# Two node pairs in each of 92 slots instead of four in 45, with finished edge rows parked in DRAM

### What does this kernel compute?

```python
q = (x @ Wq + bq).reshape(n, H, C)          # H = 8 heads, C = 32
k = (x @ Wk + bk).reshape(n, H, C)
v = (x @ Wv + bv).reshape(n, H, C)
e = (edge_attr @ We).reshape(-1, H, C)
kj = k[src] + e
alpha = jnp.einsum('ehc,ehc->eh', q[dst], kj) / jnp.sqrt(jnp.float32(C))
amax = jax.ops.segment_max(alpha, dst, num_segments=n)
ea = jnp.exp(alpha - amax[dst])
denom = jax.ops.segment_sum(ea, dst, num_segments=n)
alpha = ea / (denom[dst] + 1e-16)
msg = (v[src] + e) * alpha[:, :, None]
out = jax.ops.segment_sum(msg, dst, num_segments=n)
out = out.reshape(n, H * C) + (x @ Ws + bs)
x = _layernorm(x + out, axis=-1)
```

### What does the change do?

PER_SLOT goes from 4 to 2, so that node pairs last until slot 91 instead of slot 44. The first scatter moves from slot 48 to slot 95. The finished rows of tiles 0 to 78 (STASH) are written to a DRAM tensor `finished` by SyncE; from slot 95 on they are fetched into two buffers (RB) at four in five slots, and GpSimd scatters them from there, while the rows of tiles 79 to 195 are scattered straight from SBUF, one in a slot, with 6 buffers (RZ) instead of 36. 50 tiles instead of 42 have their rows gathered ahead: every second one from tile 96 instead of every third from tile 50. The separate q and z banks are used from tile 110 instead of tile 60 (BOTH). The flags that mark segment starts pass through two smaller buffers, since their place in SBUF is gone. The core of the diff:

```diff
@@ -41,21 +41,21 @@
 RSAME = 10
 RV = 8
 RMV = 3
-RZ = 36
+RZ, RB = 6, 2
 LAG = 8
 FLAG_STEPS = 7
 FRONT = 14
-PER_SLOT = 4
-SIGNALS = 12
-SCATTER_FROM = 48
-LATE = 11
+PER_SLOT = 2
+SCATTER_FROM = 95
 SLOTS_FIRST = 7
-FLAGS_FROM = 8
-MARKS_FROM = 40
-BOTH = 60
-AHEAD, AHEAD_FROM, AHEAD_STEP = 42, 50, 3
-
-assert RZ % SIGNALS == 0 and EDGE_GROUPS % FLAG_STEPS == 0 and ENTRIES % EB == 0 and EW <= P
+FLAGS_FROM = 2 * PER_SLOT
+MARKS_FROM = 10 * PER_SLOT
+BOTH = 110
+BACK_PACE = 4
+STASH = SCATTER_FROM - LAG - 8
+AHEAD, AHEAD_FROM, AHEAD_STEP = 50, 96, 2
+
+assert EDGE_GROUPS % FLAG_STEPS == 0 and ENTRIES % EB == 0 and EW <= P
 
@@ -85,6 +85,7 @@
 def build(nc, xt, xrows, et, slots, dst_row, flag_rows, cols, edge_ends, entry_cols, entry_row,
           wq, bq, wk, bk, wv, bv, we, ws, bs, out):
     bounds = nc.dram_tensor("bounds", [ENTRIES, D], F32)
+    finished = nc.dram_tensor("finished", [STASH, P, D], F32)
     ahead = nc.dram_tensor("ahead", [AHEAD, P, 2 * D], F32)
     with ExitStack() as ctx:
         def sb(name, shape, dt=F32):
@@ -132,9 +133,10 @@
         q = sb("q", [P, RQ, Q])
         same = sb("same", [P, RSAME, P], F32R)
         mv_part = [sb(f"mv_part{i}", [P, 2, D], F32R) for i in range(2)]
-        area = sb("area", [P, RV + RMV + 2 * EG + RZ, D])
+        area = sb("area", [P, RV + RMV + 2 * EG + RZ + RB, D])
         v, mv = area[:, 0:RV], area[:, RV:RV + RMV]
-        z_sb, zout = area[:, RV + RMV:RV + RMV + 2 * EG], area[:, RV + RMV + 2 * EG:]
+        z_sb, zout = area[:, RV + RMV:RV + RMV + 2 * EG], area[:, RV + RMV + 2 * EG:RV + RMV + 2 * EG + RZ]
+        back = area[:, RV + RMV + 2 * EG + RZ:]
         prod = sb("prod", [P, Q])
         alpha = [sb(f"alpha{p}", [P, EG * H]) for p in range(2)]
         run = sb("run", [EG * H, P])
@@ -325,9 +330,17 @@
 
             return sum((ahead_of(u) is None) == (ahead_of(t) is None) for u in range(t % RIN, t + 1, RIN))
 
-        def scattered_by(s):
-
-            return max(0, min(s - LAG - 7, (s - SCATTER_FROM + 1) * 5 // 4, TILES))
+
+
+        def stashed_at(r):
+            return len(range(r, STASH, RZ))
+
+        def uses(t):
+
+            return len(range(t % RZ, t + 1, RZ)) - (0 if t < STASH else stashed_at(t % RZ))
+
+        def back_by(s):
+            return max(0, min((s - SCATTER_FROM + 1) * BACK_PACE // 5, STASH))
 
         raw_weights = ((w_s, 0, w_y[:]), (w_kv, 0, w_raw[:, :, 0]), (w_kv, D, w_raw[:, :, 1]),
                        (w_e, 0, w_raw[:, :, 3]))
@@ -453,6 +466,16 @@
                 if 0 <= n < AHEAD:
                     sp.wait_ge(staged_in[n % 2], (n // 2 + 1) * 32)
                     sp.dma_start(ahead.ap()[n], staged[:, n % 2].rearrange("p i d -> p (i d)")).then_inc(staged_out[n % 2], 16)
+
+            def put_rows(t):
+                if 0 <= t < STASH:
+                    sp.wait_ge(rows_ready, t + 1)
+                    sp.dma_start(finished.ap()[t], zout[:, t % RZ, :]).then_inc(put[t % RZ], 16)
+
+            def fetch_rows(n):
+                sp.wait_ge(put[n % RZ], uses(n) * 16)
+                over(sp, put_out[n % RB], n // RB * 16)
+                sp.dma_start(back[:, n % RB, :], finished.ap()[n]).then_inc(fetched[n % RB], 16)
 
             def load_rows(t):
                 n = ahead_of(t)
@@ -489,6 +512,9 @@
                     p = pair_at(s, k)
                     if p is not None:
                         node_pair(p)
+                put_rows(s - LAG - 8)
+                for n in range(back_by(s + 1), back_by(s + 2)):
+                    fetch_rows(n)
                 store_staged(s - 1)
                 load_rows(s + RIN)
 
@@ -552,16 +580,25 @@
                 pool.wait_ge(vare_ready, g + 1)
                 nc.gpsimd.tensor_tensor(rstd2[g % 2][:], vare[:], half[:, 0:EG], ALU.pow).then_inc(rstd2_ready, 1)
 
+            def scatter_rows(t, rows, signal):
+                nc.gpsimd.indirect_dma_start(
+                    out=out, out_offset=bass.IndirectOffsetOnAxis(ap=where[:, t:t + 1], axis=0),
+                    in_=rows, in_offset=None, bounds_check=NP - 1, oob_is_err=False,
+                ).then_inc(signal, 16)
+
             def scatter(t):
-                if t == 0:
+                if not STASH <= t < TILES:
+                    return
+                if t == STASH:
                     for r in range(RY):
                         pool.wait_ge(stored[r], 16 * len(range(r, NODE_GROUPS, RY)))
                 pool.wait_ge(rows_ready, t + 1)
-                over(pool, scattered[t % SIGNALS], t // SIGNALS * 16)
-                nc.gpsimd.indirect_dma_start(
-                    out=out, out_offset=bass.IndirectOffsetOnAxis(ap=where[:, t:t + 1], axis=0),
-                    in_=zout[:, t % RZ, :], in_offset=None, bounds_check=NP - 1, oob_is_err=False,
-                ).then_inc(scattered[t % SIGNALS], 16)
+                over(pool, scattered[t % RZ], (uses(t) - 1) * 16)
+                scatter_rows(t, zout[:, t % RZ, :], scattered[t % RZ])
+
+            def scatter_back(n):
+                pool.wait_ge(fetched[n % RB], (n // RB + 1) * 16)
+                scatter_rows(n, back[:, n % RB, :], put_out[n % RB])
 
             def edge_slot(s):
                 if s == -2:
@@ -571,13 +608,11 @@
                 g = group_at(s, LAG + EG + 1)
                 if g is not None:
                     root(g)
-                p = pair_at(s - 1, 3)
-                if p is not None:
-                    node_pair(p)
                 gather(s + RIN)
-                for t in range(scattered_by(s - 1), scattered_by(s)):
-                    scatter(t)
-                for k in range(3):
+                scatter(s - LAG - 8)
+                for n in range(back_by(s - 1), back_by(s)):
+                    scatter_back(n)
+                for k in range(PER_SLOT):
                     p = pair_at(s, k)
                     if p is not None:
                         node_pair(p)
@@ -690,7 +725,7 @@
                 g, j = divmod(t, EG)
                 act.wait_ge(offset_ready, g + 1)
                 if t >= RZ:
-                    act.wait_ge(scattered[t % SIGNALS], ((t - RZ) // SIGNALS + 1) * 16)
+                    act.wait_ge((put if t - RZ < STASH else scattered)[t % RZ], uses(t - RZ) * 16)
                 nc.scalar.activation(zout[:, t % RZ, :], z_sb[:, t % (2 * EG), :], ACT.Identity,
                                      bias=offset[g % 2][:, j:j + 1],
                                      scale=rstd2[g % 2][:, j:j + 1]).then_inc(rows_ready, 1)
@@ -700,10 +735,8 @@
                 g = group_at(s, 5)
                 if g is not None:
                     weigh(g)
-                for at_slot, k in ((s - 1, 3), (s, 0)):
-                    p = pair_at(at_slot, k)
-                    if p is not None:
-                        node_pair(p)
+                if pair_at(s, 0) is not None:
+                    node_pair(pair_at(s, 0))
                 square_z(s - LAG - 1)
                 if s % 2 == 0:
                     high_e(s // 2 + 1)
@@ -718,8 +751,6 @@
                 if s == TAIL + 2:
                     act.wait_ge(t_below, 1)
                     nc.scalar.activation(erun, epk, ACT.Exp, scale=SCALE).then_inc(t_p, 1)
-                if pair_at(s, 2) is not None:
-                    node_pair(pair_at(s, 2))
 
             act.wait_ge(consts, 1)
             for p in range(FRONT):
@@ -1056,8 +1088,6 @@
                 if den_g is not None:
                     keep_den(den_g)
                 values(s - 1)
-                if pair_at(s - 1, 3) is not None:
-                    node_pair(pair_at(s - 1, 3))
                 if scan is not None:
                     maximum_after(scan)
                 if sums is not None:
@@ -1088,9 +1118,8 @@
                     mark_entries()
                 if 0 <= s - TAIL < 4:
                     entry_step(s - TAIL)
-                for k in (1, 2):
-                    if pair_at(s, k) is not None:
-                        node_pair(pair_at(s, k))
+                if pair_at(s, 1) is not None:
+                    node_pair(pair_at(s, 1))
 
             for p in range(FRONT):
                 node_pair(p)
@@ -1219,7 +1248,6 @@
                 aggregate(s - LAG)
                 pair(1)
                 project_kv(s)
-                pair(2)
                 project_q(s)
                 for work, first in ((turn_alpha, 4), (turn_weights, 6)):
                     g = group_at(s, first)
@@ -1227,7 +1255,6 @@
                         work(g)
                 if s == TAIL - 1:
                     pick_ends()
-                pair(3)
 
             for p in range(FRONT):
                 node_pair(p)
```

More of the change, by code:

```diff
@@ L165, in build @@
         flat = area[:].rearrange("p n d -> p (n d)")
-        late = flat[:, (RV + RMV + 2 * EG + LATE) * D:]
-        target_row = late[0:EG * H, 0:EDGE_GROUPS * P].bitcast(I32)
-        target = target_row.rearrange("p (g e) -> p g e", e=P)
+        late = flat[:, (RV + RMV) * D:]
```

(36 more changed lines are left out.)

### What does the profiler show before the change?

The page is one execution under the profiler, slowest core; times in us unless marked ns, Lnnn a source line. Parts: engine busy times, 40 slices in busy tenths (PEclk is TensorE's granted clock), DMA queues, the critical chain, the costliest instruction groups (busy, mean ns, idle before and its releaser), DMA issues. The chain is left out here.

```text
span 1418.4 us, 26960 instructions
## 1 busy us (share of the span) xinstructions
PE 1278.2 (90%) x7651; PEld 1134.3 (80%) x7651; DVE 1075.3 (76%) x3333; ACT 741.4 (52%) x2263; POOL 872.8 (62%) x748
## 2 busy tenths in 40 slices
PE   7799999999999999989888988989988889887884
PEld 6688888888888888878787887878877777776773
DVE  4788887877878778778876876877868767776773
ACT  3544555555555555556554554655555545544552
POOL 1466665666656665557765667567757656675744
PEclk9999999999999999999998999999999999999986
DMA  6899888788887885233233333334334332333311
GB/s 207 271 308 320 298 270 284 270 279 274 271 283 264 283 277 174 85 91 106 93 115 100 101 110 126 98 111 127 107 95 135 97 116 95 111 102 97 95 42 42
DMA packets 106716, 238.57 MB, mean 168 GB/s; under 512 B 24598, under 2 KB 39114, under 8 KB 106569
## 3 DMA queue, kind: packets, MB, share of 16 engines
q1 hardware_dynamic: 78152, 167.50, 34.9%
q0 software_dynamic: 28416, 69.35, 15.9%
HBM read 156.05 MB, written 88.78 MB: 173 GB/s over the span
## 5 line engine op out<-in xcount | busy, mean ns | idle before, releaser
L533 POOL DMA_INDIRECT rows_in<-xrows_dram,slot x308 | 374.7, 1216 | 85.0 <-issue 82.1
L1138 PE MATMUL bank<-w_y,xT 128*128 128x256 f32 x1568 | 372.6, 384 | 17.1 <-DVEq L753 8.7
L1158 PE MATMUL bank<-w_kv,sd 128*128 128x512 f32 x1176 | 333.7, 419 | 4.8 <-issue 4.8
L1138 PEld LDWEIGHTS bank<-w_y,xT 128*128 128x128 f32 x1568 | 288.2, 192 | 52.2 <-DVEq L753 8.7
L561 POOL DMA_INDIRECT out_dram<-area,where x196 | 225.7, 1151 | 68.3 <-issue 56.9
L1158 PEld LDWEIGHTS bank<-w_kv,sd 128*128 128x128 f32 x1176 | 224.4, 201 | 47.4 <-issue 8.8
L627 ACT ACTIVATE square<-y 128x256 f32<-128x256 f32 x392 | 160.4, 410 | 166.0 <-DVE var L834 95.2
L652 ACT COPY kv<-bank 128x512 f32<-128x512 f32 x196 | 113.3, 578 | 214.8 <-remote 144.6
L1158 PE MATMUL bank<-w_s,sd 128*128 128x256 f32 x1176 | 202.1, 308 | 13.5 <-issue 11.7
L637 ACT CAST sd<-bank 128x512 fp32r<-128x512 f32 x196 | 115.4, 589 | 151.9 <-PE bank L1150 86.1
L1158 PEld LDWEIGHTS bank<-w_e,e_part 128*128 128x128 f32 x1176 | 171.0, 193 | 26.2 <-issue 9.3
(11 more groups left out here) (123 smaller groups left out, 1821.4 us busy)
## 6 DMA issues: line engine op xcount, KB each, us to landing
xT<-xt_dram SPq DMA_DIRECT2D x98, 512.0 KB
out_dram<-y SPq DMA_DIRECT2D x98, 512.0 KB
eT<-et_dram SPq DMA_DIRECT2D x98, 256.0 KB
dst_all<-dst_row_dram SPq DMA_DIRECT2D x49, 256.0 KB
ahead<-rows_in SPq DMA_DIRECT2D x42, 256.0 KB
rows_in<-ahead SPq DMA_DIRECT2D x84, 128.0 KB
rows_in<-xrows_dram,slot POOLq DMA_INDIRECT x392
out_dram<-area,where POOLq DMA_INDIRECT x196
```

The costliest lines, as they stand in the source:

```text
L533: nc.gpsimd.indirect_dma_start(out=rows_in[:, t % RIN, i, :], out_offset=None, in_=xrows, in_offset=bass.IndirectOffsetOnAxis(ap=slot[:, t ...
L1138: ins = nc.tensor.matmul(node_bank(p)[:, i * D:(i + 1) * D], xT[:, u % RX, c, 2 * b + i, :], w_y[:, c, :], start=(c == 0), stop=(c == KC - 1))
L1158: ins = nc.tensor.matmul(to, rows[a][:, c * P:(c + 1) * P], weights[b][:, c, :], start=(first and n == 0), stop=(last and n == len(terms) ...
```

### What were the times without the change?

| | before |
|---|---|
| time, median of 3 runs (lowest to highest) | 1407.49 us (1404.36 to 1421.9) |
| the profiled execution: its time, its span | 1420.23 us, 1418.4 us |
| TensorE matmuls busy | 1278.2 us (90% of the span) |
| VectorE busy | 1075.3 us (76%) |
| GpSimd busy | 872.8 us (62%) |
| ScalarE busy | 741.4 us (52%) |
| DMA, mean over the span | 168 GB/s |

### What was predicted before the run?

TensorE alone was to bound slots with pairs, and the loop with VectorE those without. With 36 us given back and 7 us allowed against it, the forecast was 1378 us, range 1354 to 1405.

### Did it help?

The kernel now needs 1.1% less time.

The changed kernel takes 1398.32 us (median of 10 runs, 1386.88 to 1413.51) against 1411.59 us before (10 runs, 1404.36 to 1421.9). The ratio is 0.9889, 95% interval 0.9848 to 0.993: faster by 1.1%, about half of what was forecast. Ratios here are of means and leave out executions in a slower state, as the one of 1413.51 us. The profiled execution took 1393.59 us with a span of 1391.8 us.

What follows compares the result with a forecast made beforehand.

Steps and rivals of the forecast that it cites:

- The gain in the stretch with pairs: Over 94 slots with two pairs: 7.87 us a slot, 740 us against 776 before, giving back 36 us.
- loop with VectorE: Slots without pairs, 5.31 us each: TensorE waits for low parts of gathered rows and for scores; pairs should fill this idle time.
- The price behind the pairs: From slot 95: 1.8 scatters a slot at 1.15 us, GpSimd off the path; 7 us allowed for copies delaying SyncE's loads.
- The way in which it was to end slower: Last 100 slots: SyncE, held by returned blocks' scatters, brings edge rows late; 6.0 us not 5.31, 69 us back; slower 0.09.

### Why was the prediction half right?

**The main cause.** The change gains 42 us where the pairs lie and loses most of it again behind them, in the last 101 edge tiles (94 to 195), which have no pairs beside them. What those tiles cost is set by how many indirect DMAs GpSimd issues there one after another, and the change moves all 196 scatters to slot 95 and later: 181 of them are issued in those 101 tiles, against 125 before. With 79 of those scatters left out the changed kernel took 1282 us and not 1398, and those tiles 464.0 us and not 571.3; with 79 gathers put in their place 1390 us; with 79 GpSimd powers of the same length, 1263 us. It is the further indirect DMA that costs, on average 1.33 us each on top of two in a slot, and not GpSimd's time, the copies over DRAM or SyncE's waits. In the changed kernel TensorE's stalls inside products begin only behind the eighth or a later DMA that GpSimd issues with no other operation between: such rows are 11 or 12 long there, eight without the 79 scatters, at most four with the powers.

**The gain in the stretch with pairs: right in size, wrong in its reason.** I forecast 7.87 us for a slot with two pairs and 36 us gained over 94 slots. The 94 tiles took 704.0 us and not 740.6, so 36.6 us less, and 5.5 us more were gained ahead of tile 0. (I had worked out 740 and 776; both were too long by the same 36 us, so the difference held.) But I held that the slots with one tile alone took 5.31 us because TensorE waits there in a loop with VectorE. This step failed. With the scatters of tiles 0 to 78 left out of the kernel before, and the loop with VectorE as it was, the same slots (tiles 46 to 93) took 4.36 us and not 5.26, with TensorE busy for 208.5 of 209.1 us. The waits for VectorE that I read in TensorE's row went away with the scatters, so the loop was not what bound. Between the two rows that I took from that view of TensorE's waits stood one that I passed over, at the line of all products, where it waits for no engine:

```profile
PE bank L1158 <- issue: 23.9, 42, 4.8
```

So single tiles have next to no idle time to fill once the scatters are gone from their slots, and the change took 57 scatters out of those 48 slots. That the size came out all the same is in part luck: it was worked out from TensorE's busy time, which doesn't ask where the idle time comes from. Whether pairs would have filled it with the scatters left in place was not run.

**The price behind the pairs: the term that was mis-sized.** I priced a scatter at GpSimd's 1.15 us of issue, called it off the path, and allowed 7 us for the last slots. They gave back 15 us in the profiled executions and, by the medians, up to 29. This term took the gain below the forecast. The count explains the direction: 278 indirect DMAs in the last 101 tiles after, 125 + 144 = 269 before, so 9 more, as an estimate at 1.33 us 12 us. What of the rest is chance between executions and what is cause, these runs don't settle.

**Why GpSimd's row misled.** GpSimd was busy for 63% of the last 101 tiles (361.7 of 571.3 us) and waited 118 us more for VectorE, so it looked like an engine with room. Its row tells what issuing a DMA costs GpSimd, and not what it costs TensorE: TensorE's stalls inside products, which wait for no engine, carry the releaser "issue". They are 20.6 us by themselves; the rest of the added idle time is mostly waits for other engines, which came and went with them, and that the stalls set these off is inferred. A second loss comes with them: with the 79 scatters the granted clock of the last 101 tiles stood at the lower of its two levels (1.2 of 2.4 GHz) for 88.7 us in 16 stretches, each behind idle time of TensorE, and its mean was 0.92; without them it was 3.4 us, and the mean 1.00. The same matmuls were busy 42 us longer, beside 65 us more of idle time. That the clock falls where idle time is agrees with the Trainium skill, TensorE: Matmul & The Clock Gate, "What's actually happening", which has the slower of the clock's two levels as the state without activity and the faster one as earned by it.

**The way in which it was to end slower: not the mechanism.** I feared that SyncE, held by the scatters of returned blocks, would bring rows late. The hold was real, 153.2 us in 32 waits. With eight return buffers in place of two it was gone, and the kernel took 1391 us (ratio to before 0.9854, 0.9767 to 0.9941) against 0.9889 (0.9848 to 0.993) for the change itself: no difference that these intervals show. SyncE had waited 500.8 us for VectorE before the change, at its loads of edge attributes, and the hold only took from that slack.

**Why the same scatters cost the kernel before less.** There, tiles 0 to 78 were scattered in slots 48 to 111, which held about 1.3 gathers each besides; leaving those 79 scatters out saved 54 us. In the changed kernel they come on top of 1.98 indirect DMAs in a slot and cost 105 us. Up to about two in a slot, which is eight in a row of four tiles, the slot stays at 4.4 to 4.6 us; at 2.5 it is 5.3 and at 2.75 it is 5.7. That the first ones are nearly free is read from these four points, not from a run that varied the count step by step.

### What carries over to other kernels?

Count the indirect DMAs that GpSimd issues in each stage, and price a further one by a run that leaves some out, not by GpSimd's row; moving them out of one crowded stage into another moves the loss with them. Look too at how many it issues in a row: the same 200 or so, broken up by other GpSimd operations, went with 442.2 us and not 464.0. No run kept all the scatters and broke up their rows; that is the next thing to try. Where a matmul engine shows idle time with the releaser "issue" in the middle of a product, or a clock below full in a stage that should be bound by it, ask what another engine issues at that moment before believing the waits named beside it. A gain from spreading work is worth checking with the suspect work removed: here leaving out 79 scatters showed 105 us where the change had moved 13.

### What did the runs show of the hardware that was not expected?

TensorE stalls when GpSimd issues many indirect DMAs in a row. In the last 101 tiles, all 32 stalls inside products (over 0.2 us between two weight loads of one product) in the changed kernel began behind the eighth to twelfth DMA that GpSimd issued with no other operation between; where no row was longer than eight, 1.4 us of stalls were left, and where powers cut the rows to four or fewer, at the same count of DMAs, there were none, and the 101 tiles took 442.2 us and not 464.0. The Trainium skill, SBUF — State Buffer, "Who interferes with whom", which is about the ports of SBUF, says that "DMA never contends with a compute engine"; these runs show the same tiles 23% longer (571.3 against 464.0 us) with 79 more DMAs issued by GpSimd, while 24 GB/s more of copies issued by SyncE cost nothing (462.9 against 464.0 us). No run shows that the conflict is at those ports, so the sentence is not refuted; it can't be used to call such a DMA free for TensorE.

The row also fits where there is no stall: in the stretch with pairs GpSimd issues its indirect DMAs about as densely in time (four in a slot at first, one in 1.9 us, against one in 2.05 us behind the pairs), but the powers for the pairs stand between them, 100 of its 101 rows are two or four long, and no product shows a stall there.

How a row of indirect DMAs reaches TensorE's issue stays open. In the six traces with many stalls each began 3 to 16 us behind the start of a 16 KiB packet of an instruction queue, of which one comes in some 22 us. So the supply of instructions to TensorE is a candidate, but the work for each group of four tiles has nearly the same period, and no run separates the two.
